# Cross attention of layer 3: score tiles in a ring of four PSUM banks one tile ahead, turned probabilities in two banks, exponentials last on ScalarE

## Chip, cores and metric

One core of one Trainium2 chip. The metric is the time of one execution on the device, in microseconds. The median of three runs of the kernel before is 3092.43 us (3085.84 to 3094.76).

## What is computed

The reference is a stream `x` of 2 x 1024 rows of 256, through four layers, each a gated cross attention to a context of 77 rows and a gated second part (sign network, mixture of experts, product-key experts, transformer block). The change is in the cross attention of layer 3 alone. Of it the reference says:

```python
xn = _layernorm(x, ln_gamma, ln_beta)
q = (xn @ w_q).reshape(B, SQ, NUM_HEADS, DIM_HEAD)
kv = context @ w_kv
k, v = jnp.split(kv, 2, axis=-1)
...
scores = jnp.einsum('bqhd,bkhd->bhqk', q * SCALE, k)
attn = jax.nn.softmax(scores, axis=-1)
out = jnp.einsum('bhqk,bkhd->bqhd', attn, v).reshape(B, SQ, INNER)
out = out @ w_out + b_out
return out * jnp.tanh(gate[0])
```

It is called as `x = x + jnp.tanh(g_xattn[3]) * _L3_xattn_ref(_layernorm(x), ctx_1024, ...)`, with 16 heads of 64.

## The kernel before

The program is a row of stages with a barrier of all engines between any two (`STAGES`, `Stage`); `cross_attention` (line 314) is the seventh of eight and runs for layer 3 only. The stage first calls `fold_context`, which multiplies queries' and keys' weights into one matrix `scores_w` of 256 x 1232 (16 heads of 77 keys) for each batch, and values' and output weights into `values_w` of 1232 x 256. The change doesn't touch it.

What is left runs over 16 tiles of 128 rows (`TILES`). Each engine has a program of its own, written out by hand; the order of its calls is the order of its work, and semaphores join the engines. For tile n:

- `turn_x(n)`, TensorE, L355: two transposes of the normalised rows into PSUM. `high_x(n)`, ScalarE, L421: two activations that apply the affine part and round to fp32r. `low_x(n)`, VectorE, L467 and L472: the same in full precision, and the remainder. `xT` has two buffers.
- `scores(n, bank)`, TensorE, L367: six products each into three banks, of 462, 462 and 308 columns (6, 6 and 4 heads).
- `centre(n)`, VectorE: row maximum of each head (L477), then scores minus maximum into `probs` (L483). `exponent(n)`, ScalarE, L429: one activation of 1232 columns in place. `normalise(n)`, VectorE: sums (L489), reciprocal (L490), product (L491), which gives `probs_ready`.
- `turn_probs(n, k)`, TensorE, L382: the ten transposes of the probabilities, as fills of 4, 4 and 2. `turned_probs(n, k)`, ScalarE: their copies to SBUF as `probsT`, L437 for the first two fills, L440 and L441 for the third.
- `attend(n)`, TensorE, L392: ten chunks of `probsT` times `values_w` (twenty matmul records). `add_up(n)`, VectorE, L497: adds to `g.x`, which gives `tile_done`.

The eight PSUM banks: scores of even tiles in 0 to 2, of odd ones in 3 to 5 (`SC`), turned probabilities in 6 (`PT`), and bank 7 (`OUT`) shared by attend's result in its first half and the turned x in its second. TensorE runs its scores two tiles ahead: between the fills of tile n stand the banks of `scores(n + 2, k)`, and `turn_x(n + 3)` after the first. Each fill waits until the copy of the fill before is done, as there is one bank. ScalarE's order for tile n is: copy of fill 0, `high_x(n + 3)`, `exponent(n + 1)`, copies of fills 1 and 2. VectorE's: `add_up(n - 1)`, `centre(n + 1)`, `low_x(n + 3)`, `normalise(n + 1)`.

Of the kernel before, what the change touches and what calls it, by code (L numbers as in the profile page):

```python
# [21 lines left out]
ALU = mybir.AluOpType  # L22
# [291 lines left out]
def cross_attention(nc, g, dram, layer):  # L314
# [3 lines left out]
    with ExitStack() as ctx:  # L318
# [15 lines left out]
        xT_psum_ready, xT_high, xT_whole_ready, xT_ready, scores_ready, centred, exp_done, probs_ready, pT_psum_ready, pT_ready, \  # L334
            y_ready, tile_done = (st.sem(n) for n in (
                "xT_psum_ready", "xT_high", "xT_whole_ready", "xT_ready", "scores_ready", "centred", "exp_done", "probs_ready",
                "pT_psum_ready", "pT_ready", "y_ready", "tile_done"))
        SC, PT, OUT = 0, 6, 7
# [3 lines left out]
        def score_banks(n):  # L342
            first = SC + 3 * (n % 2)
            return [(slice(0, 12), ps[:, first:first + 2, 0:HPB * NKEY].rearrange("p b (h k) -> p b h k", k=NKEY)),
                    (slice(12, 16), ps[:, first + 2:first + 3, 0:4 * NKEY].rearrange("p b (h k) -> p b h k", k=NKEY))]

        @block.tensor
        def _(pe):
            def turn_x(n):
                if 0 < n <= 3:  # L350
                    pe.wait_ge(xT_ready, n)
                if n > 3:
                    pe.wait_ge(tile_done, n - 3)
                for c in range(DC):
                    last = nc.tensor.transpose(ps[:, OUT, D + c * P:D + (c + 1) * P], xn[:, n, c * P:(c + 1) * P], g.ident[:])  # L355
                last.then_inc(xT_psum_ready, 1)

            def scores(n, bank):
                b = n // TB
                j, h0, heads = HEAD_BANKS[bank]  # L360
                cols = slice(h0 * NKEY, (h0 + heads) * NKEY)
                out = ps[:, SC + 3 * (n % 2) + j, 0:heads * NKEY]
                if bank == 0:
                    pe.wait_ge(xT_ready, n + 1)
                for c in range(DC):
                    for left, right in PASSES:
                        last = nc.tensor.matmul(out, xT[:, n % 2, left, c, :], scores_w[:, right, b, c, cols],  # L367
                                                start=(c + left + right == 0), stop=(full and (c, left, right) == (DC - 1, 0, 1)))
                if not full:
                    last = nc.tensor.matmul(out, ones[:], scores_b[:, b, cols], start=False, stop=True)  # L370
                if bank == 2:
                    last.then_inc(scores_ready, 1)

            def turn_probs(n, k):
                first, chunks = PT_FILLS[k]
                if 3 * n + k:
                    pe.wait_ge(pT_ready, 3 * n + k)
                flat_probs = probs[:, n % 2].rearrange("p h k -> p (h k)")
                for i in range(chunks):
                    c = first + i  # L380
                    w = P if c < HKC - 1 else HK_LAST
                    last = nc.tensor.transpose(ps[0:w, PT, i * P:(i + 1) * P], flat_probs[:, c * P:c * P + w], g.ident[:])  # L382
                last.then_inc(pT_psum_ready, 1)

            def attend(n):
                pe.wait_ge(pT_ready, 3 * n + 3)
                pe.wait_ge(xT_ready, min(n + 4, TILES))
# [10 lines left out]
            for n in range(2):  # L398
                for bank in range(3):
                    scores(n, bank)  # L400
                turn_x(n + 1)
            for n in range(TILES):
                pe.wait_ge(probs_ready, n + 1)
                for k in range(3):
                    turn_probs(n, k)
                    if n + 2 < TILES:
                        scores(n + 2, k)
                    if k == 0 and n + 3 < TILES:
                        turn_x(n + 3)
                attend(n)  # L410

        @block.scalar
        def _(act):
            def high_x(n):
                act.wait_ge(xT_psum_ready, n + 1)
                if n >= 2:
                    act.wait_ge(scores_ready, n - 1)
                for c in range(DC):
                    src, dst = ps[:, OUT, D + c * P:D + (c + 1) * P], xT[:, n % 2, 0, c, :]
# [6 lines left out]
            def exponent(n):  # L426
                act.wait_ge(centred, n + 1)
# [3 lines left out]
            def turned_probs(n, k):  # L431
# [4 lines left out]
                if k < 2:  # L436
                    last = nc.scalar.activation(probsT[:, n % 2, first:first + chunks, :].rearrange("p c n -> p (c n)"), ps[:, PT, :],  # L437
                                                ACT.Copy)
                else:
                    nc.scalar.activation(probsT[:, n % 2, 8, :], ps[:, PT, 0:P], ACT.Copy)  # L440
                    last = nc.scalar.activation(probsT[0:HK_LAST, n % 2, 9, :], ps[0:HK_LAST, PT, P:2 * P], ACT.Copy)  # L441
# [5 lines left out]
            high_x(2)  # L447
            exponent(0)
            for n in range(TILES):
                turned_probs(n, 0)  # L450
                if n + 3 < TILES:
                    high_x(n + 3)
                if n + 1 < TILES:
                    exponent(n + 1)
                turned_probs(n, 1)
                turned_probs(n, 2)

        @block.vector
        def _(dve):
            s = Steps(dve, steps_done)  # L460

            def low_x(n):
                src = ps[:, OUT, D:2 * D].rearrange("p (c n) -> p c n", c=DC)
# [2413 lines left out]
```

## Time and profile before

| | us |
|---|---|
| median of three runs | 3092.43 |
| the profiled execution | 3064.11 |
| its span, first to last instruction | 3062.3 |
| TensorE busy | 2585.5 (84%) |
| VectorE busy | 2054.4 (67%) |
| ScalarE busy | 1090.5 (36%) |
| granted TensorE clock, mean of the span | 0.922 |

The profile shows one execution. Engines are PE (TensorE matmul), PEld (its weight loads, which overlap), DVE (VectorE), ACT (ScalarE). L is a line of the kernel before. Times of single instructions are counted from the start of the span. Matmuls are pipelined: their recorded durations reach over the start of the next, so TensorE's work is better read from start to start. The granted clock is a share of 2.4 GHz: 1.00 is that, 0.50 is 1.2 GHz.

### The profile page before, as it was taken

To read this page: it belongs to the slowest core of one execution; us is meant where nothing else is said; L and a number is where in the kernel's file an instruction comes from. 1 tells how busy PE (TensorE), PEld (TensorE's weight loads), DVE (VectorE), ACT (ScalarE), POOL (GpSimd) and SP (SyncE) were. 2 spreads that over 40 slices of the span, in tenths; PEclk is the share of its full clock that TensorE was granted. 3 is DMA by queue.
4 is the path that set the end of the run, shared out by engine and by line. 5 is a ranking of instruction groups with operands and counts; after the bars stand their busy time and mean duration, and the time that the engine had idled before them with its cause. 6 is when DMAs were issued, how large, how long until landed. Compare 5 with 4: busy or idle time off the path is not lost. (4 is left out here: it accounts for less than half of the span.)

```text
span 3062.3 us, 57839 instructions
## 1 busy us (share of the span) xinstructions
PE 2585.5 (84%) x23817; PEld 2245.4 (73%) x23842; DVE 2054.4 (67%) x5600; ACT 1090.5 (36%) x2088; POOL 327.6 (11%) x310
## 2 busy tenths in 40 slices
PE   5997977999679699999999999967854688866994
PEld 4786866999668589899999989956742344456994
DVE  4334666777566598887888888765656566536774
ACT  2321533666335131222223222203313155533663
POOL 0002002444120000000000000010000000003552
PEclk8998987999889799999999999989988599978997
DMA  2000004555300300000000000010003100014664
GB/s 68 1 1 20 1 18 149 211 201 202 129 20 1 145 2 2 2 2 2 2 2 2 2 2 2 2 58 1 1 7 106 44 33 33 18 34 143 208 218 147
DMA packets 59680, 171.40 MB, mean 56 GB/s; under 512 B 14489, under 2 KB 40346, under 8 KB 53018
## 3 DMA queue, kind: packets, MB, share of 16 engines
q0 software_dynamic: 15456, 110.90, 10.4%
q1 hardware_dynamic: 43962, 56.80, 5.6%
q8 instruction: 189, 3.10, 0.4%
q14 instruction: 73, 0.60, 0.1%
HBM read 141.20 MB, written 26.21 MB: 55 GB/s over the span
## 5 line engine op out<-in xcount | busy, mean ns | idle before, releaser
L1657 PE MATMUL ps<-ex_xT,ex_parts 128*115 128x256 f32 (+1 forms) x2760 | 355.4, 285 | 19.4 <-DVE ex_parts L1745 16.0
L1657 PEld LDWEIGHTS ps<-ex_xT,ex_parts 128*115 128x115 f32 (+1 forms) x2760 | 338.1, 185 | 24.0 <-issue 19.9
L1919 PE MATMUL ps<-pk_valueT,pk_hot 128*64 128x32 f32 x8192 | 309.2, 263 | 0.7 <-ACT pk_valueT L2004 0.7
L1919 PEld LDWEIGHTS ps<-pk_valueT,pk_hot 128*64 128x64 f32 x8192 | 306.6, 154 | 2.7 <-ACT pk_valueT L2004 0.9
L1892 PE MATMUL ps<-pk_xT,pk_down 128*128 128x128 f32 x2048 | 254.0, 278 | 0.0
L2621 DVE TENSOR_REDUCE ah_partial<-ps 128x8 f32<-128x1024 f32 (+2 forms) x192 | 178.3, 954 | 95.5 <-PE ps L2495 93.0
L1892 PEld LDWEIGHTS ps<-pk_xT,pk_down 128*128 128x128 f32 x2048 | 239.0, 192 | 1.3 <-issue 0.5
L1929 PE MATMUL ps<-pk_up,pk_hidden 128*128 128x256 f32 x1024 | 223.8, 379 | 1.6 <-DVE pk_hidden L2116 1.6
L1929 PEld LDWEIGHTS ps<-pk_up,pk_hidden 128*128 128x128 f32 x1024 | 194.4, 190 | 34.2 <-issue 6.7
L1990 ACT ACTIVATE pk_hidden<-ps 128x512 f32<-128x512 f32 x128 | 77.1, 603 | 374.3 <-PE ps L1892 374.3
L1745 DVE TENSOR_TENSOR ex_parts<-mx_raw,ex_parts 128x690 fp32r<-128x690 f32 (+4 forms) x253 | 203.9, 852 | 4.7 <-ACT ex_parts L1700 3.8
L1700 ACT ACTIVATE ex_parts<-mx_raw 128x690 fp32r<-128x690 f32 (+4 forms) x253 | 177.1, 761 | 54.5 <-PEq L137 54.5
L2581 ACT ACTIVATE ah_probs<-ps 128x1024 f32<-128x1024 f32 (+1 forms) x160 | 145.2, 938 | 127.4 <-PE ps L2514 127.2
L1673 PE MATMUL ps<-ex_parts,ex_h_parts 115*128 115x256 f32 (+1 forms) x1380 | 183.2, 282 | 2.7 <-DVE ex_h_parts L1768 2.7
L2116 DVE TENSOR_TENSOR pk_hidden<-pk_hidden,ps 128x512 f32<-128x512 f32 x128 | 86.0, 682 | 138.5 <-PE ps L1919 138.0
L2097 DVE SCALAR_TENSOR_TENSOR pk_value<-pk_value,pk_least 128x512 f32<-128x512 f32 x256 | 175.3, 747 | 2.3
L1673 PEld LDWEIGHTS ps<-ex_parts,ex_h_parts 115*128 115x128 f32 (+1 forms) x1380 | 172.4, 190 | 3.1 <-DVE ex_h_parts L1768 3.1
L2092 DVE TENSOR_TENSOR pk_value<-pk_best,pk_sims 128x512 f32<-128x512 f32 x256 | 159.3, 684 | 0.1
L2107 DVE TENSOR_TENSOR pk_hot<-pk_numberT,pk_iota 128x1024 f32<-128x1024 f32 x128 | 153.3, 1218 | 0.0
L1906 PE MATMUL ps<-g_ident,pk_value 128*128 128x128 f32 x1024 | 138.7, 284 | 11.8 <-DVE pk_value L2097 11.8
L2004 ACT ACTIVATE pk_valueT<-ps 128x512 f32<-128x512 f32 x256 | 137.7, 602 | 15.5 <-PE ps L1906 15.2
L1906 PEld LDWEIGHTS ps<-g_ident,pk_value 128*128 128x128 f32 x1024 | 129.7, 194 | 12.2 <-DVE pk_value L2097 12.2
(379 smaller groups left out, 4425.9 us busy)
## 6 DMA issues: line engine op xcount, KB each, us to landing
ex_results<-result SPq DMA_DIRECT2D x32, 256.0 KB, 3.0
q_parts<-ph_qkT SPq DMA_DIRECT2D x12, 512.0 KB, 4.1
ah_q<-q_parts SPq DMA_DIRECT2D x32, 192.0 KB
normal<-rt_rows SPq DMA_DIRECT2D x2, 2048.0 KB, 7.5
pk_down<-in_L_ffn_down SPq DMA_DIRECT2D x1, 4096.0 KB, 17.9
pk_up<-in_L_ffn_up SPq DMA_DIRECT2D x1, 4096.0 KB
ah_k<-k_parts SPq DMA_DIRECT2D x16, 192.0 KB
g_x<-in_x SPq DMA_DIRECT2D x1, 2048.0 KB
```

The costliest lines, as they stand in the source:

```text
L1657: last = nc.tensor.matmul(ps[0:R, bank, j * SLOTS:(j + 1) * SLOTS], parts[:, b % 2, left, w:w + R], xT[:, b % 2, right, k, :], start=(k + ...
L1673: last = nc.tensor.matmul(ps[:, Y + n, 0:D], h_parts[0:R, u % 2, left, j * SLOTS + n * P:j * SLOTS + (n + 1) * P], parts[0:R, b % 2, right ...
L1700: nc.scalar.activation(parts[:, b % 2, 0, start:start + size], raw[:, b % 2, start:start + size], ACT.Copy)\
L1745: nc.vector.tensor_tensor(parts[:, b % 2, 1, start:start + size], raw[:, b % 2, start:start + size], parts[:, b % 2, 0, start:start + size ...
L1892: last = nc.tensor.matmul(ps[:, bank, n * P:(n + 1) * P], down[:, c, 4 * k + n, :], xT[:, t % 2, c, :], start=(c == 0), stop=(c == DC - 1))
L1906: last = nc.tensor.transpose(ps[:, bank, n * P:(n + 1) * P], value[:, half, :, :, 4 * own + n].rearrange("p h a -> p (h a)"), g.ident[:])
L1919: last = nc.tensor.matmul(ps[half * KEYS:(half + 1) * KEYS, W + n % WBUF, i * HALF:(i + 1) * HALF], hot[:, n % RING, i, :], valueT[:, half ...
L1929: last = nc.tensor.matmul(ps[:, Y, 0:D], hidden[:, j, :], up[:, j, :], start=(j == 0), stop=(j == HALF - 1))
L2092: last = nc.vector.tensor_tensor(value[:, half, h], ranked[:, h, 0, :].unsqueeze(2).broadcast_to([P, TOP, HALF]), keys[:, h].unsqueeze(1). ...
L2097: nc.vector.scalar_tensor_tensor(out=part, in0=part, scalar=least[:, h:h + 1], in1=part, op0=ALU.is_ge, op1=ALU.mult).then_inc(value_ready, 1)
L2107: nc.vector.tensor_tensor(hot[:, n % RING], tokens.unsqueeze(2).broadcast_to([P, CHUNK, KEYS]), iota[:].unsqueeze(1).broadcast_to([P, CHUN ...
L2621: return nc.vector.tensor_reduce(partial[:, n % 2, sort, :, p, t], src, AX_X, ALU.max)
```

## The change

- Scores go to a ring of four banks, 0 to 3: bank (3n + j) % 4 for part j of tile n (`score_bank`). TensorE runs them one tile ahead, not two: `scores(n + 1, 0)` and `(n + 1, 1)` before the fills of tile n, `(n + 1, 2)` and `turn_x(n + 2)` between fill 0 and fill 1. Nothing stands between fill 1, fill 2 and `attend(n)`. From the fifth bank on each waits for the subtraction that read the bank before.
- Turned probabilities alternate between banks 4 and 5 (`turned_bank`), and a fill waits for the copy of the fill before the last.
- Attend's result has bank 6 (`OUT`), the turned x bank 7 (`XB`). `turn_x` waits for `low_x` of the tile before, and `attend` no longer waits for `xT_ready`.
- ScalarE: copy 0, `high_x(n + 2)`, copies 1 and 2, and `exponent(n + 1)` last.
- VectorE: `centre` is split by bank, with one semaphore count for each bank (`scored`, `max_done`, `centred`): maxima of banks 0 and 1, subtractions of 0 and 1, maximum and subtraction of 2. At the start `centre(0)` stands before `low_x(1)`, and x is prepared for two tiles rather than three.

The diff, cut to its core (left out are the declarations of semaphores, the bank index in the remaining copies, and the branches for kernels without the affine part):

```diff
-        SC, PT, OUT = 0, 6, 7
+        SC, SCBUF, PT, OUT, XB = 0, 4, 4, 6, 7
...
-        def score_banks(n):
-            first = SC + 3 * (n % 2)
-            return [(slice(0, 12), ps[:, first:first + 2, 0:HPB * NKEY].rearrange("p b (h k) -> p b h k", k=NKEY)),
-                    (slice(12, 16), ps[:, first + 2:first + 3, 0:4 * NKEY].rearrange("p b (h k) -> p b h k", k=NKEY))]
+        def score_bank(n, j):
+            _, h0, heads = HEAD_BANKS[j]
+            return slice(h0, h0 + heads), ps[:, SC + (3 * n + j) % SCBUF, 0:heads * NKEY]
+
+        def turned_bank(n, k):
+            return PT + (3 * n + k) % 2
...
             def turn_x(n):
-                if 0 < n <= 3:
+                if n:
                     pe.wait_ge(xT_ready, n)
-                if n > 3:
-                    pe.wait_ge(tile_done, n - 3)
                 for c in range(DC):
-                    last = nc.tensor.transpose(ps[:, OUT, D + c * P:D + (c + 1) * P], xn[:, n, c * P:(c + 1) * P], g.ident[:])
+                    last = nc.tensor.transpose(ps[:, XB, c * P:(c + 1) * P], xn[:, n, c * P:(c + 1) * P], g.ident[:])
                 last.then_inc(xT_psum_ready, 1)
...
-            def scores(n, bank):
-                b = n // TB
...
-                out = ps[:, SC + 3 * (n % 2) + j, 0:heads * NKEY]
-                if bank == 0:
+            def scores(n, j):
+                fill = 3 * n + j
+                heads, out = score_bank(n, j)
+                cols = slice(heads.start * NKEY, heads.stop * NKEY)
+                if j == 0:
                     pe.wait_ge(xT_ready, n + 1)
+                if fill >= SCBUF:
+                    pe.wait_ge(centred, fill - SCBUF + 1)
                 for c in range(DC):
                     for left, right in PASSES:
...
-                if not full:
-                    last = nc.tensor.matmul(out, ones[:], scores_b[:, b, cols], start=False, stop=True)
-                if bank == 2:
-                    last.then_inc(scores_ready, 1)
+                        last = nc.tensor.matmul(out, xT[:, n % 2, left, c, :], scores_w[:, right, n // TB, c, cols],
+                                                start=(c + left + right == 0), stop=((c, left, right) == (DC - 1, 0, 1)))
+                last.then_inc(scored, 1)
...
-                if 3 * n + k:
-                    pe.wait_ge(pT_ready, 3 * n + k)
+                if 3 * n + k >= 2:
+                    pe.wait_ge(pT_ready, 3 * n + k - 1)
...
-                    last = nc.tensor.transpose(ps[0:w, PT, i * P:(i + 1) * P], flat_probs[:, c * P:c * P + w], g.ident[:])
+                    last = nc.tensor.transpose(ps[0:w, turned_bank(n, k), i * P:(i + 1) * P], flat_probs[:, c * P:c * P + w], g.ident[:])
                 last.then_inc(pT_psum_ready, 1)
 
             def attend(n):
                 pe.wait_ge(pT_ready, 3 * n + 3)
-                pe.wait_ge(xT_ready, min(n + 4, TILES))
...
-            for n in range(2):
-                for bank in range(3):
-                    scores(n, bank)
-                turn_x(n + 1)
+            for j in range(3):
+                scores(0, j)
+            turn_x(1)
             for n in range(TILES):
+                if n + 1 < TILES:
+                    scores(n + 1, 0)
+                    scores(n + 1, 1)
                 pe.wait_ge(probs_ready, n + 1)
-                for k in range(3):
-                    turn_probs(n, k)
-                    if n + 2 < TILES:
-                        scores(n + 2, k)
-                    if k == 0 and n + 3 < TILES:
-                        turn_x(n + 3)
+                turn_probs(n, 0)
+                if n + 1 < TILES:
+                    scores(n + 1, 2)
+                if n + 2 < TILES:
+                    turn_x(n + 2)
+                turn_probs(n, 1)
+                turn_probs(n, 2)
                 attend(n)
...
             def high_x(n):
                 act.wait_ge(xT_psum_ready, n + 1)
                 if n >= 2:
-                    act.wait_ge(scores_ready, n - 1)
+                    act.wait_ge(scored, 3 * (n - 1))
...
             def exponent(n):
-                act.wait_ge(centred, n + 1)
+                act.wait_ge(centred, 3 * n + 3)
...
             high_x(0)
             high_x(1)
-            high_x(2)
             exponent(0)
             for n in range(TILES):
                 turned_probs(n, 0)
-                if n + 3 < TILES:
-                    high_x(n + 3)
+                if n + 2 < TILES:
+                    high_x(n + 2)
+                turned_probs(n, 1)
+                turned_probs(n, 2)
                 if n + 1 < TILES:
                     exponent(n + 1)
-                turned_probs(n, 1)
-                turned_probs(n, 2)
 
...
+            def row_maxima(n, j):
+                dve.wait_ge(scored, 3 * n + j + 1)
+                heads, bank = score_bank(n, j)
+                nc.vector.tensor_reduce(row_max[:, heads], bank.rearrange("p (h k) -> p h k", k=NKEY), AX_X, ALU.max)\
+                    .then_inc(max_done, 1)
+
+            def subtract(n, j):
+                heads, bank = score_bank(n, j)
+                width = heads.stop - heads.start
+                dve.wait_ge(max_done, 3 * n + j + 1)
+                nc.vector.tensor_tensor(probs[:, n % 2, heads, :], bank.rearrange("p (h k) -> p h k", k=NKEY),
+                                        row_max[:, heads].unsqueeze(2).broadcast_to([P, width, NKEY]), ALU.subtract).then_inc(centred, 1)
+
             def centre(n):
-                dve.wait_ge(scores_ready, n + 1)
-                for heads, bank in score_banks(n):
-                    last = nc.vector.tensor_reduce(row_max[:, heads].rearrange("p (b h) -> p b h", b=bank.shape[1]), bank, AX_X, ALU.max)
-                s.link(last)
+                row_maxima(n, 0)
+                row_maxima(n, 1)
                 if n >= 2:
                     dve.wait_ge(pT_psum_ready, 3 * (n - 1))
-                for heads, bank in score_banks(n):
-                    wide = row_max[:, heads].rearrange("p (b h) -> p b h", b=bank.shape[1]).unsqueeze(3).broadcast_to(bank.shape)
-                    last = nc.vector.tensor_tensor(probs[:, n % 2, heads, :].rearrange("p (b h) k -> p b h k", b=bank.shape[1]), bank, wide,
-                                                   ALU.subtract)
-                last.then_inc(centred, 1)
+                subtract(n, 0)
+                subtract(n, 1)
+                row_maxima(n, 2)
+                subtract(n, 2)
...
             low_x(0)
+            centre(0)
             low_x(1)
-            centre(0)
-            low_x(2)
             normalise(0)
             for n in range(TILES):
                 if n:
                     add_up(n - 1)
                 if n + 1 < TILES:
                     centre(n + 1)
-                if n + 3 < TILES:
-                    low_x(n + 3)
+                if n + 2 < TILES:
+                    low_x(n + 2)
                 if n + 1 < TILES:
                     normalise(n + 1)
```

## Rows read from the trace of the kernel before

**Rows 1.** The page, its first line: span and instructions of the profiled execution.
```profile
span 3062.3 us, 57839 instructions
```

**Rows 2.** Time-ordered list, last two tiles: start us, us, engine, line, op, out<-in, count [idle <-releaser].
```profile
2267.51 0.60 PE L382 MATMUL ps<-g_ident,xa_probs 128*128 128x128 f32 x4
...
2271.11 6.27 PE L392 MATMUL ps<-xa_values_w,xa_probsT 128*128 128x256 f32 x20 [0.53 <-ACT xa_probsT L441]
2277.42 0.42 DVE L497 TENSOR_TENSOR g_x<-g_x,ps 128x256 f32<-128x256 f32 x1 [9.29 <-PE ps L392]
```

**Rows 3.** Time-ordered list of one tile in mid-stage.
```profile
2168.16 0.60 PE L382 MATMUL ps<-g_ident,xa_probs 128*128 128x128 f32 x4
...
2168.52 1.50 PE L367 MATMUL ps<-xa_scores_w,xa_xT 128*128 128x462 f32 x6
...
2169.86 0.38 PE L355 MATMUL ps<-g_ident,xa_xn 128*128 128x128 f32 x2
...
2170.08 0.60 PE L382 MATMUL ps<-g_ident,xa_probs 128*128 128x128 f32 x4
...
2170.28 0.81 ACT L421 ACTIVATE xa_xT<-ps,xa_affine 128x128 fp32r<-128x128 f32 x2 [0.88 <-PE ps L355]
...
2171.77 1.23 ACT L429 ACTIVATE xa_probs<-xa_probs 128x1232 f32<-128x1232 f32 x1 [0.69 <-DVE xa_probs L483]
...
2172.91 0.58 ACT L437 ACTIVATE xa_probsT<-ps 128x512 f32<-128x512 f32 x1
...
2173.54 0.44 PE L382 MATMUL ps<-g_ident,xa_probs 128*128 128x128 f32 x2 [1.60 <-ACT xa_probsT L437]
...
2173.73 1.09 PE L367 MATMUL ps<-xa_scores_w,xa_xT 128*128 128x308 f32 x6
2174.01 0.28 ACT L440 ACTIVATE xa_probsT<-ps 128x128 f32<-128x128 f32 x1 [0.53 <-PE ps L382]
2174.19 0.26 ACT L441 ACTIVATE xa_probsT<-ps 80x128 f32<-80x128 f32 x1
...
2174.66 4.48 PE L392 MATMUL ps<-xa_values_w,xa_probsT 128*128 128x256 f32 x20
2174.79 1.44 DVE L491 TENSOR_TENSOR xa_probs<-xa_probs,xa_row_sum 128x1232 f32<-128x1232 f32 x1
...
2178.98 0.60 PE L382 MATMUL ps<-g_ident,xa_probs 128*128 128x128 f32 x4
```

**Rows 4.** Waits of the stage, 2080 to 2275: who <- whom: us, times, longest.
```profile
PE ps L382 <- ACT xa_probsT L437: 26.5, 17, 3.4
```

**Rows 5.** Stretches: length, busy us of each engine, granted PE clock, DMA share, GB/s.
```profile
2168.16:2178.98 10.82, 9.22 (x52) 7.99 (x51) 7.54 (x11) 3.56 (x7) 0.00 (x0) 1.00 0.01 2
...
2098.00:2100.00 2.00, 0.00 (x0) 0.00 (x0) 0.99 (x1) 0.98 (x1) 0.00 (x0) 0.50 0.00 0
```

**Rows 6.** Groups by line and shape, 2080 to 2275: count, busy us, mean ns of one.
```profile
L477 DVE TENSOR_REDUCE xa_row_max<-ps 128x12 f32<-128x924 f32 x16 | 17.8, 1112 | 0.0
...
L477 DVE TENSOR_REDUCE xa_row_max<-ps 128x4 f32<-128x308 f32 x16 | 7.5, 468 | 0.0
```

**Rows 7.** Time-ordered list, start of the stage.
```profile
2084.40 5.02 PE L367 MATMUL ps<-xa_scores_w,xa_xT 128*128 128x462 f32 x18 [3.10 <-DVE xa_xT L472]
...
2091.76 3.61 PE L367 MATMUL ps<-xa_scores_w,xa_xT 128*128 128x462 f32 x18 [2.12 <-DVE xa_xT L472]
...
2096.45 1.28 ACT L429 ACT_TABLE_LOAD   x1
...
2102.27 1.11 PE L382 MATMUL ps<-g_ident,xa_probs 128*128 128x128 f32 x4 [6.67 <-DVE xa_probs L491]
...
2114.05 0.60 PE L382 MATMUL ps<-g_ident,xa_probs 128*128 128x128 f32 x4
```

**Rows 8.** Line 995, the exponential of layers 1 and 2: duration ns min/median/max, first and last start.
```profile
L995 ACT ACTIVATE xh_probs<-xh_probs x32: 1229/1230/1232, 304.4 to 1000.7; 128x1232 f32<-128x1232 f32 x32
L995 ACT ACT_TABLE_LOAD  x2: 1283/1283/1283, 296.7 to 871.5; - x2
```

More of the change, by code:

```diff
@@ L333, in cross_attention @@
         steps_done, constants = st.sem("steps_done"), st.sem("constants")
-        xT_psum_ready, xT_high, xT_whole_ready, xT_ready, scores_ready, centred, exp_done, probs_ready, pT_psum_ready, pT_ready, \
+        xT_psum_ready, xT_high, xT_whole_ready, xT_ready, scored, max_done, centred, exp_done, probs_ready, pT_psum_ready, pT_ready, \
             y_ready, tile_done = (st.sem(n) for n in (
-                "xT_psum_ready", "xT_high", "xT_whole_ready", "xT_ready", "scores_ready", "centred", "exp_done", "probs_ready",
+                "xT_psum_ready", "xT_high", "xT_whole_ready", "xT_ready", "scored", "max_done", "centred", "exp_done", "probs_ready",
                 "pT_psum_ready", "pT_ready", "y_ready", "tile_done"))
-        SC, PT, OUT = 0, 6, 7
+        SC, SCBUF, PT, OUT, XB = 0, 4, 4, 6, 7
         PT_FILLS = ((0, 4), (4, 4), (8, 2))
         block = st.block()
-        def score_banks(n):
-            first = SC + 3 * (n % 2)
-            return [(slice(0, 12), ps[:, first:first + 2, 0:HPB * NKEY].rearrange("p b (h k) -> p b h k", k=NKEY)),
-                    (slice(12, 16), ps[:, first + 2:first + 3, 0:4 * NKEY].rearrange("p b (h k) -> p b h k", k=NKEY))]
+        def score_bank(n, j):
[3 more added lines that the diff above has]
+            return PT + (3 * n + k) % 2
         @block.tensor
@@ L416, in high_x @@
                 if n >= 2:
-                    act.wait_ge(scores_ready, n - 1)
+                    act.wait_ge(scored, 3 * (n - 1))
                 for c in range(DC):
-                    src, dst = ps[:, OUT, D + c * P:D + (c + 1) * P], xT[:, n % 2, 0, c, :]
+                    src, dst = ps[:, XB, c * P:(c + 1) * P], xT[:, n % 2, 0, c, :]
                     if full:
@@ L436, in turned_probs @@
                 if k < 2:
-                    last = nc.scalar.activation(probsT[:, n % 2, first:first + chunks, :].rearrange("p c n -> p (c n)"), ps[:, PT, :],
+                    last = nc.scalar.activation(probsT[:, n % 2, first:first + chunks, :].rearrange("p c n -> p (c n)"), ps[:, turned_bank(n, k), :],
                                                 ACT.Copy)
                 else:
-                    nc.scalar.activation(probsT[:, n % 2, 8, :], ps[:, PT, 0:P], ACT.Copy)
-                    last = nc.scalar.activation(probsT[0:HK_LAST, n % 2, 9, :], ps[0:HK_LAST, PT, P:2 * P], ACT.Copy)
+                    nc.scalar.activation(probsT[:, n % 2, 8, :], ps[:, turned_bank(n, k), 0:P], ACT.Copy)
+                    last = nc.scalar.activation(probsT[0:HK_LAST, n % 2, 9, :], ps[0:HK_LAST, turned_bank(n, k), P:2 * P], ACT.Copy)
                 last.then_inc(pT_ready, 1)
@@ L462, in low_x @@
             def low_x(n):
-                src = ps[:, OUT, D:2 * D].rearrange("p (c n) -> p c n", c=DC)
+                src = ps[:, XB, 0:D].rearrange("p (c n) -> p c n", c=DC)
                 dve.wait_ge(xT_high, n + 1)
```

4 lines of the change are left out of this document (removed).

## Prediction

> **What bounds the kernel now.** The span is 3062.3 us [rows 1] and the change touches one stage of it, so I looked for that stage first: the last instruction of `cross_attention`, an `add_up`, ends at 2277.42 + 0.42 = 2277.84 [rows 2]. Between its barriers nothing overlaps with the stages around it, so what it loses or gains there the whole kernel loses or gains. Second view, the time-ordered list of one tile in mid-stage [rows 3]. One tile takes 2178.98 - 2168.16 = 10.82 us. TensorE's own work in it, from start to start: first turned fill 0.36, first score bank 1.34, the two x transposes 0.22, second fill again 0.36, second score bank again 1.34, third fill 0.19, third score bank 0.93, the product with the values 2178.98 - 2174.66 = 4.32. That is 9.06, which leaves a hole of 1.76 us per tile. Third view, the waits: the hole stands before the turned fills, released by ScalarE's copy of the fill before, 26.5 us in all [rows 4]. Why ScalarE is late is seen in the list of the tile [rows 3]: it holds `exponent(n+1)` (2171.77, 1.23 us) in front of the second copy, which therefore starts at 2172.91 though its fill had been written since 2170.7, and the one PSUM bank PT lets no third fill in before. VectorE is busy 7.54 us of the 10.82 and ScalarE 3.56 [rows 5]: neither is the bound. The stage is bound by TensorE plus this hole, and at both ends by latency.
>
> **Step 1, the steady tile.** I lay out the new order from the start of `turn_probs(n,0)` = 0, with the durations of [rows 3].
> TensorE: fill 0 at 0; `scores(n+1,2)` 0.36; `turn_x(n+2)` 1.29; fill 1 at 1.51; fill 2 at 1.87, for which bank PT must be free, and it is, since copy 0 ran 0.64 to 1.24. At 2.06 TensorE has nothing left but `attend(n)`, which needs all three copies. Before the change a score bank of 0.93 us stood there.
> ScalarE: `high_x(n+2)` starts 0.42 after the x transposes (2169.86 to 2170.28), at 1.71, and takes 0.81, to 2.52. Copy 1 starts at about 2.43, as successive activations overlap by some 0.1 (2171.77 + 1.23 against 2172.91), ends 3.01; the two pieces of copy 2 take 2174.19 + 0.26 - 2174.01 = 0.44 and end at 3.35. The weight load of the attend follows by 0.06, its first product some 0.15 later: 3.56. So the old hole of 1.76 goes, and a new one of 3.56 - 2.06 = 1.50 takes its place, behind ScalarE's x copy. That is the main point of this forecast: the exponential is off this path, but the cover over the last copies is gone too.
> After it: attend 4.32 to 7.88, two score banks 2.68 to 10.56. I take 10.6, a gain of 0.22 per tile. Bounds: 1.2 for the hole if copy 1 closes up perfectly behind `high_x`, and 1.8 if handovers cost 0.3 more; period 10.3 to 10.9.
>
> **Step 2, whether the probabilities are there in time.** `probs_ready(n+2)` must come before 10.6. VectorE: the larger row maximum goes from one instruction of 924 columns (1112 ns) into two of 462; by its 308 column form (468 ns) a column costs 1.045 ns and an instruction 0.146 us [rows 6]. The same for the subtraction: 0.3 us more work per tile, 7.8 of 10.6. In order: the maximum of bank 1, then two subtractions, end at about 2.1 (its scores landed at 0.2), maximum and subtraction of bank 2 at 3.1, `low_x` 1.2 more beside the exponential, which runs 3.35 to 4.58 right behind the copies. From the exponential's end to the end of the last `normalise` instruction it was 2174.79 + 1.44 - (2171.77 + 1.23) = 3.23 [rows 3]: ready at 7.8. So 2.8 us of slack cover the extra VectorE work, the later exponential, and the finer waits; if that cover were gone the extra 0.3 would cost 5 us over 16 tiles.
> The other added waits (`centred` before a score bank is reused, `tile_done` no longer holding `turn_x`) are satisfied several us early: bank (3n+j)%4 was last read one tile before. Nothing on the DMA queues is moved. Moving x into bank 7 alone and y into bank 6 costs nothing; it only drops attend's wait on `xT_ready`.
>
> **Step 3, the head.** Now the first fill starts at 2102.27 [rows 7], after six score banks, three x tiles, and `exponent(0)` behind `high_x(2)`. New: the scores of tile 0 run as now, 5.02 us from 2084.40 to 2089.4; `high_x(1)`, whose x transposes follow that burst, ends near 2090.5 (start of the transposes at 2089.26 by the score banks' times, then 0.42 + 0.81). VectorE no longer waits for the third bank: the last bank's six products are 0.93, so the maximum of bank 1 runs from 2088.6, the last subtraction ends near 2091.5. The table load of 1.28 us has to precede `exponent(0)`. In the trace's other stage with this construction the load started 7.7 us before its exponential [rows 8], thus before the wait, so I place it at 2090.5 to 2091.8, the exponential to 2093.0, ready 3.23 later at 2096.2. On TensorE `scores(1,0)` and `(1,1)` wait for `low_x(1)`. Now that step takes from 2090.5 to the second burst at 2091.76 [rows 7], 1.2 us; from 2091.5 on it ends at 2092.7, and the two banks end at 2095.4 at full clock. If the clock falls in the idle 3 us before, they lose at least what the first burst lost (5.02 - 3.61 = 1.4) and at most double their time: 2096.8 to 2098.1. I take 2097.0: 5.3 us earlier. The first tile then took 2114.05 - 2102.27 = 11.78, because TensorE had idled 6.7 us before the first `probs_ready` [rows 7] and its clock was 0.50 [rows 5]; with at most 1.6 us of idling before it, it takes the ordinary 10.6: 1.2 more.
> ScalarE: Activation LUTs, section "What ACT_TABLE_LOAD costs", in the Trainium skill, adds a drain of 1.38 us to the load; by it the first tile would come up to 1.4 us later. The trace doesn't agree: 2096.45 + 1.28 for the load + 1.23 + 3.23 is 2102.19, and the first fill started at 2102.27 [rows 7], so there is no room for a drain and I leave it out.
>
> **Step 4, the tail.** Tile 14 has no score banks after its attend. Without `turn_x` the copies end at 2.84, attend 3.05 to 7.4, and `probs_ready` at 7.6 is the later: 7.65 us. Last tile: fills at 0, 0.36 and, after copy 0, 1.29; copies to 2.19; attend from 2.40, 4.48 to its modelled end, `add_up` 0.42: 7.3 us. Before, the last tile took 2277.84 - 2267.51 = 10.3, with three fills one by one through a single bank and then an attend of 6.27 us instead of 4.48 because the clock had dropped [rows 2].
>
> **Sum.** 2097.0 + 14 x 10.6 + 7.65 + 7.3 = 2260.35 against 2277.84: 17.5 us. Of it 5.3 + 1.2 head, 13 x 0.22 = 2.9 steady, 8.1 tiles 14 and 15. The profiled execution took 3064.11 with its launch, 28.3 under the median of 3092.43; I can't see what the timed runs lose more, and nothing says that it lies here, so the microseconds are carried over as they are: 3092.4 - 17.5 = 3074.9. Bounds: hole 0.3 longer over 14 tiles 4.2, first tile 1.1 later, last attend at the low clock 1.9: 10.3 saved. The other way hole 0.3 shorter (4.2) and first tile at 2096.2 (0.8): 22.5 saved. With some 4 us for the median's own movement (the three runs span 9): 3065 to 3087, and 3089 to take in part of the second rival.
>
> **Rivals.**
> A, slower: the hole before attend costs the clock. A score bank breaks the transposes and the wait now; afterwards TensorE does no scores or attends from 1.29 to 3.56, 2.27 us, against 1.95 (1.76 and a fill) before. If the clock falls in each, attend takes 6.27 instead of 4.48 [rows 2], 15 x 1.8 = 27 more, net 27 - 17.5 = 9.5 slower, 3102, and it decides once such a stretch is enough for the chip to take the clock back. For it: before the first tile the clock read 0.50 between 2098 and 2100 [rows 5], some 3 us after TensorE's last product, so not much longer than the new stretch. Against: that idleness was unbroken, while here three turned fills and two x transposes stand in the stretch and leave only 1.5 us empty; and the old tile, with an empty hole of 1.76, longer than the new one, was granted 1.00 [rows 5]. TensorE: Matmul & The Clock Gate, section "Why this matters for your kernels", in the Trainium skill, warns of idle gaps between bursts of matmuls dropping the clock to half; that is this rival's rule, and the trace shows it for the longer gap only. 5%.
> B, no change that can be told: the ends give less than I think (first tile at 2098, slower clock in tile 0 by 1.2, last attend slow 1.9) and the steady hole is as long as the old, 3.6 more. 17.5 - 1 - 1.2 - 1.9 - 3.6 = 9.8, and a little more of it, or an unlucky median, comes under 0.3% (9.3 us; about what a measurement of this kernel can tell from no change). 3084. For it: the chain ScalarE x copy, copy, copy is really there. 18%.
> C, the change does all that its order suggests: no hole, period 9.06. That would be 14 x 1.5 = 21 more saved, 3054. Against it: nothing stands between fill 2 and attend to hide three activations. 2%.
> D, VectorE becomes the bound: only if the period fell under 8.1, which excludes it unless C holds; no chance of its own.
>
> **How the numbers follow.** Forecast 75%, A 5%, B 18%, C 2%. Faster by over 0.3%: 75 + 2 = 77%. Within: 17%. Slower: 6%, with a point taken from B for what the profile can't show.
>
> **What would show it.** Right: the fills' waits on ScalarE gone, in their place waits of attend's line on the copies of the third fill, about 1.3 to 1.6 us x 14 or more; fills' wait on `normalise` only in tiles 0 and 15; tile period 10.5 to 10.7; first fill near 2097; last `add_up` near 2260; granted clock 1.00 from the second tile on, and last attend at 4.5. Wrong: attends of 6 us in mid-stage (A); period 9.1 (C); first fill after 2099 or `probs` releasing fills in every tile.

## The result, and the profile after

| | before | after |
|---|---|---|
| median, 13 runs each | 3080.02 us (3063.4 to 3094.76) | 3054.53 us (3048.16 to 3074.48) |
| ratio, 95% interval | | 0.9931 [0.9908, 0.9954] |
| profiled execution | 3064.11 us, span 3062.3 | 3051.98 us, span 3050.2 |
| stage: first scores to end of last `add_up` | 193.44 us | 172.30 us |

The kernel is 0.7% faster, as the forecast said in direction, but its time lies below the forecast range of 3065 to 3089. The stage lost 21.14 us (17.5 were forecast), and 21.14 of 3080 is a ratio of 0.9931, just what was timed. The two medians differ by more, 25.5 us; the averages of the 13 runs each, 3080.0 and 3059.1, by 20.9. The profiled execution shows only 12.1 us less; where the other 9 went is shown at the end of this section.

One tile of the changed kernel in mid-stage, time-ordered list, same columns as [rows 3]:

```profile
2106.90 0.60 PE L380 MATMUL ps<-g_ident,xa_probs 128*128 128x128 f32 x4
...
2107.25 1.10 PE L368 MATMUL ps<-xa_scores_w,xa_xT 128*128 128x308 f32 x6
...
2108.19 0.38 PE L355 MATMUL ps<-g_ident,xa_xn 128*128 128x128 f32 x2
...
2108.41 0.82 PE L380 MATMUL ps<-g_ident,xa_probs 128*128 128x128 f32 x6
2108.61 0.81 ACT L421 ACTIVATE xa_xT<-ps,xa_affine 128x128 fp32r<-128x128 f32 x2 [0.48 <-PE ps L355]
...
2109.25 0.48 DVE L483 TENSOR_TENSOR xa_probs<-ps,xa_row_max 128x308 f32<-128x308 f32 x1
2109.31 0.59 ACT L437 ACTIVATE xa_probsT<-ps 128x512 f32<-128x512 f32 x1
...
2109.79 0.28 ACT L440 ACTIVATE xa_probsT<-ps 128x128 f32<-128x128 f32 x1
2109.95 0.28 ACT L441 ACTIVATE xa_probsT<-ps 80x128 f32<-80x128 f32 x1
2110.11 1.24 ACT L429 ACTIVATE xa_probs<-xa_probs 128x1232 f32<-128x1232 f32 x1
...
2110.28 4.59 PE L389 MATMUL ps<-xa_values_w,xa_probsT 128*128 128x256 f32 x20 [1.05 <-ACT xa_probsT L441]
...
2113.13 1.44 DVE L500 TENSOR_TENSOR xa_probs<-xa_probs,xa_row_sum 128x1232 f32<-128x1232 f32 x1
...
2114.51 2.89 PE L368 MATMUL ps<-xa_scores_w,xa_xT 128*128 128x462 f32 x12
...
2117.24 0.60 PE L380 MATMUL ps<-g_ident,xa_probs 128*128 128x128 f32 x4
```

A tile takes 2117.24 - 2106.90 = 10.34 us. The hole before the third fill is gone: fills 1 and 2 come in one burst of six. A new hole stands before attend, released by L441, the last copy, at the end of ScalarE's chain of x copy and the copies of fills 1 and 2. `probs` (L500) is ready at 2114.57, 2.7 us before the next fill 0.

The waits of the stage and the tile's stretch, where [rows 4] had the fills (L382) waiting 26.5 us for L437, and [rows 5] 7.54 us of VectorE (a window's columns are length; busy us of PE, PEld, DVE, ACT and POOL; granted PE clock; DMA share; GB/s):

```profile
PE ps L389 <- ACT xa_probsT L441: 16.0, 16, 1.1
...
PE ps L380 <- ACT xa_probsT L437: 0.3, 1, 0.3
```

```profile
2106.90:2117.24 10.34, 9.29 (x52) 8.19 (x51) 7.85 (x13) 3.33 (x7) 0.00 (x0) 1.00 0.01 2
```

The start and the end of the stage, against [rows 7] and [rows 2]:

```profile
2083.46 6.16 PE L368 MATMUL ps<-xa_scores_w,xa_xT 128*128 128x462 f32 x18 [3.10 <-DVE xa_xT L471]
...
2090.60 0.48 DVE L483 TENSOR_TENSOR xa_probs<-ps,xa_row_max 128x308 f32<-128x308 f32 x1
2090.70 1.28 ACT L429 ACT_TABLE_LOAD   x1
...
2091.99 1.23 ACT L429 ACTIVATE xa_probs<-xa_probs 128x1232 f32<-128x1232 f32 x1
...
2092.23 4.34 PE L368 MATMUL ps<-xa_scores_w,xa_xT 128*128 128x462 f32 x12 [2.39 <-DVE xa_xT L471]
...
2096.52 0.66 PE L380 MATMUL ps<-g_ident,xa_probs 128*128 128x128 f32 x4
...
2248.40 1.09 PE L380 MATMUL ps<-g_ident,xa_probs 128*128 128x128 f32 x8
...
2250.71 4.59 PE L389 MATMUL ps<-xa_values_w,xa_probsT 128*128 128x256 f32 x20 [0.53 <-ACT xa_probsT L441]
2255.34 0.42 DVE L506 TENSOR_TENSOR g_x<-g_x,ps 128x256 f32<-128x256 f32 x1 [6.37 <-PE ps L389]
```

The 21.1 us by place, from the starts of fill 0 in both lists: first scores to first fill 17.86 -> 13.06 (4.8); first tile 11.79 -> 10.38 (1.4); thirteen tiles 10.82 -> 10.32 (6.5); tile 14 12.84 -> 7.38 (5.5); last tile 10.33 -> 7.35 (3.0). Before the change the clock had dropped in tile 14 too, not only in the last one. TensorE waited 3.43 us before its third fill, and its attend took 6.41 us:

```profile
2261.26 6.41 PE L392 MATMUL ps<-xa_values_w,xa_probsT 128*128 128x256 f32 x20 [0.53 <-ACT xa_probsT L441]
```

And what the profiled execution gave back lies behind the stage, which the change doesn't touch: 784.5 us before, 794.4 after, 9.9 longer (the stages in front were 0.9 shorter). The same piece of work of stage 8, 290 us behind the stage's end, before and after:

```profile
2568.00:2596.00 28.00, 24.68 (x237) 12.56 (x240) 19.46 (x24) 15.87 (x18) 0.00 (x0) 1.00 0.12 43
```

```profile
2546.00:2574.00 28.00, 26.73 (x158) 13.36 (x160) 13.27 (x13) 10.99 (x13) 0.00 (x0) 0.51 0.11 43
```

The granted clock was 1.00 in one and 0.51 in the other, and 158 matmuls were recorded for 237: some 9.3 us of work not done in these 28. Such spells fall elsewhere in another execution of one kernel: the repeat of the changed kernel (run 9) had 1.00 there, but 0.79 for 0.82 in the 290 us ahead of it.

### The profile page after: what moved, and what is told of

It is laid out like the page before. It is cut to its first block and busy times, and to the rows that moved or that the text cites. A ratio compares the mean times of both kernels' runs of the same rounds, so it can differ in the third digit from the quotient of the medians.

```text
span 3050.2 us, 57884 instructions
## 1 busy us (share of the span) xinstructions
PE 2592.6 (85%) x23817; PEld 2251.0 (74%) x23842; DVE 2058.9 (68%) x5632; ACT 1087.5 (36%) x2088; POOL 330.4 (11%) x310
## 5 line engine op out<-in xcount | busy, mean ns | idle before, releaser
L1914 PE MATMUL ps<-g_ident,pk_value 128*128 128x128 f32 x1024 | 138.5, 284 | 11.9 <-DVE pk_value L2105 11.9
```

The lines of the kernel that those rows point to most:

```text
L1914: last = nc.tensor.transpose(ps[:, bank, n * P:(n + 1) * P], value[:, half, :, :, 4 * own + n].rearrange("p h a -> p (h a)"), g.ident[:])
```

## Experiments

The stage's time is read from each trace (first scores to the end of the last `add_up`), since the changed kernel's two traces agree in it to 0.9 us, while whole executions of one kernel spread over up to 31. A ratio is against the runs of the kernel before that were timed beside that variant. "Fill" is the first fill 0 after the first scores, "tile" the period in mid-stage.

| run | fill | tile | stage | ratio to before |
|---|---|---|---|---|
| before | 17.86 | 10.82 | 193.4 | |
| after | 13.06 | 10.32 | 172.3 | 0.9931 [0.9908, 0.9954] |
| after, again | 12.26 | 10.31 | 171.4 | 0.9900 [0.9863, 0.9936] |
| before, exponential last | 17.85 | 9.17 | 166.8 | 0.9896 [0.9846, 0.9945] |
| after, exponential early | 12.85 | 13.6 | 219.9 | one run, 3101.4 us |
| after, one bank | 13.00 | 10.97 | 183.2 | one run, 3075.5 us |
| after, x copy behind copies | 13.22 | 10.05 | 168.8 | one run, 3051.4 us |
| before, start alone | 16.94 | 10.82 | 193.1 | one run, 3087.3 us |
| after, score bank before attend | 12.83 | 9.73 | 164.6 | one run, 3045.8 us |
| before with three edits | 16.74 | 9.17 | 161.8 | 0.9899 [0.9858, 0.9940] |
| after, two score banks between | 13.22 | 9.38 | 162.4 | 0.9913 [0.9882, 0.9944] |

**1. The order of ScalarE alone, on the kernel before.**

```diff
                 turned_probs(n, 0)
                 if n + 3 < TILES:
                     high_x(n + 3)
-                if n + 1 < TILES:
-                    exponent(n + 1)
                 turned_probs(n, 1)
                 turned_probs(n, 2)
+                if n + 1 < TILES:
+                    exponent(n + 1)
```

> The kernel before with ScalarE's order alone changed: copies of fills 1 and 2 before exponent(n+1). Six score banks, one bank for turned probabilities, two tiles ahead as before. Theory (the order of the exponential makes the hole): the third fill no longer waits, since copy 1 ends 3.42 us after fill 0 and the fill comes at 3.62; attend comes at 4.74 with its copies done at 4.53; the exponential runs 4.45 to 5.68 and the probabilities are ready 3.23 later at 8.9, just ahead of TensorE's 9.06. Period 9.1 to 9.3 instead of 10.82, so the stage from its first scores to the last add_up takes 168 to 172 us (193.4 before, 172.3 after the change). Rival (the gain of the change is from its finer waits and the two banks): period stays within 0.2 of 10.82 and the stage within 3 us of 193.

Measured: period 9.17 us, stage 166.8. The rival falls. This one move takes 26.6 us off the stage, the whole change 21.1; the stage is even a little shorter than the 168 to 172 expected. Tile 14 goes from 12.84 to 8.13 by it, while the last tile stays at 10.31, with an attend of 6.21. TensorE in mid-stage:

```profile
2172.22 0.60 PE L382 MATMUL ps<-g_ident,xa_probs 128*128 128x128 f32 x4
2172.58 1.50 PE L367 MATMUL ps<-xa_scores_w,xa_xT 128*128 128x462 f32 x6
2173.91 0.38 PE L355 MATMUL ps<-g_ident,xa_xn 128*128 128x128 f32 x2
2174.13 0.60 PE L382 MATMUL ps<-g_ident,xa_probs 128*128 128x128 f32 x4
2174.49 1.50 PE L367 MATMUL ps<-xa_scores_w,xa_xT 128*128 128x462 f32 x6
2175.83 0.38 PE L382 MATMUL ps<-g_ident,xa_probs 128*128 128x128 f32 x2
2175.97 1.09 PE L367 MATMUL ps<-xa_scores_w,xa_xT 128*128 128x308 f32 x6
2177.00 4.56 PE L392 MATMUL ps<-xa_values_w,xa_probsT 128*128 128x256 f32 x20
2181.39 0.60 PE L382 MATMUL ps<-g_ident,xa_probs 128*128 128x128 f32 x4
```

No row has an idle time before it: every copy runs beside a score bank. The changed kernel's tile is 10.32 - 9.17 = 1.15 us longer. Most of that is the order of TensorE (two banks before the fills, nothing between the last fills and attend): run 8, which moves two score banks back between them, wins 0.94 of it.

**2. The exponential put back in front of the copies, on the changed kernel.**

```diff
                 turned_probs(n, 0)
                 if n + 2 < TILES:
                     high_x(n + 2)
-                turned_probs(n, 1)
-                turned_probs(n, 2)
                 if n + 1 < TILES:
                     exponent(n + 1)
+                turned_probs(n, 1)
+                turned_probs(n, 2)
```

> The changed kernel with the exponential put back before copies 1 and 2 on ScalarE. Theory: the copies wait for centred (2.85 us after fill 0) and for the exponential to 4.1, attend starts at 5.0 instead of 3.4; period 11.9 instead of 10.34, stage 196 us, slower than before the change. The empty stretch of TensorE grows to 2.9 us, so this run also tells whether the clock falls in such a stretch: if it does, attends of 6 us and a period over 13. Rival (the order of ScalarE matters little, the ring and the two banks make the gain): period under 10.8.

Measured: period 13.6 and stage 219.9, 26 us slower than before the change. The rival falls. The theory's 11.9 came out only in one tile (the twelfth, 11.91, attend 4.59 behind a hole of 2.64 us); in the others the second branch of its condition came true:

```profile
2168.32 6.27 PE L389 MATMUL ps<-xa_values_w,xa_probsT 128*128 128x256 f32 x20 [2.63 <-ACT xa_probsT L441]
```

```profile
2166.80:2168.50 1.70, 0.18 (x1) 0.19 (x2) 1.47 (x3) 1.46 (x4) 0.00 (x0) 1.00 0.00 0
2168.50:2170.20 1.70, 1.70 (x7) 1.42 (x7) 1.63 (x3) 0.00 (x0) 0.00 (x0) 0.77 0.00 0
2170.20:2171.90 1.70, 1.70 (x6) 1.35 (x5) 0.49 (x1) 0.00 (x0) 0.00 (x0) 0.50 0.00 0
```

With 2.63 us empty before it (3.67 without scores or attends), the clock falls soon after attend has begun, and attend takes 6.27 us for 4.59. So rival A of the prediction is a real mechanism of this stage: behind a hole of 1.05 us by the same column the clock stayed at 1.00, behind one of 2.63 it fell in 14 of 15 tiles. The section "Why this matters for your kernels" of TensorE: Matmul & The Clock Gate, in the Trainium skill, warns that idle gaps between bursts of matmuls put the clock back to half. This run agrees in kind, at 1.7 us a tile, though its holes are somewhat shorter than the gaps that the section names.

**3. One bank for the turned probabilities, on the changed kernel.**

```diff
-            return PT + (3 * n + k) % 2
+            return PT
...
-                if 3 * n + k >= 2:
-                    pe.wait_ge(pT_ready, 3 * n + k - 1)
+                if 3 * n + k:
+                    pe.wait_ge(pT_ready, 3 * n + k)
```

> The changed kernel with one bank for the turned probabilities and the old wait of each fill for the copy before. Theory: fill 2 waits for copy 1 (end at 3.0), its copies end at 3.96 instead of 3.33, attend starts 0.65 later; period 11.0 instead of 10.34, stage 172.3 + 15 x 0.65 + 0.6 at the end = 183 us. Rival (the second bank is hidden): period 10.3, stage 172.

Measured 10.97 and 183.2, as expected. The third fill now waits, and its copies after it:

```profile
2165.28 0.44 PE L380 MATMUL ps<-g_ident,xa_probs 128*128 128x128 f32 x2 [0.95 <-ACT xa_probsT L437]
2166.24 4.59 PE L389 MATMUL ps<-xa_values_w,xa_probsT 128*128 128x256 f32 x20 [0.53 <-ACT xa_probsT L441]
```

Within the one-tile order the second bank is worth 10.9 us; in run 1, with score banks between the fills, one bank was enough in mid-stage, though not in the last tile (run 7).

**4. ScalarE's x copy behind the three copies, on the changed kernel** (`high_x(n + 2)` moved behind `turned_probs(n, 2)`).

> The changed kernel with high_x(n+2) moved behind the three copies on ScalarE. Theory (the new hole before attend ends with ScalarE's x copy plus copies): copy 1 starts when fill 1 has landed, 2.15, copies end at 3.08 instead of 3.33, period 10.1 instead of 10.34, stage 168.7 us; only 0.25, since the two copies then wait for TensorE's transposes. Rival (high_x isn't on the path): period unchanged.

Measured 10.05 and 168.8: `high_x` is on the path, with the small weight expected. Hole 0.79 in the column where it was 1.05.

**5. One score bank moved in front of attend, on the changed kernel.**

```diff
                 turn_probs(n, 0)
-                if n + 1 < TILES:
-                    scores(n + 1, 2)
                 if n + 2 < TILES:
                     turn_x(n + 2)
                 turn_probs(n, 1)
                 turn_probs(n, 2)
+                if n + 1 < TILES:
+                    scores(n + 1, 2)
                 attend(n)
```

> The changed kernel with TensorE's order after fill 0 turned: x transposes, fills 1 and 2, then the third score bank, then attend. Theory (what is left of the hole is ScalarE's high_x and copies with nothing of TensorE's beside them): the score bank of 0.93 covers copies, high_x starts 0.9 us earlier, attend starts 2.83 after fill 0 with its copies instead of 3.38; period 9.8 instead of 10.34 and stage 164 us. Rival (attend waits for something else, such as tile_done): period stays above 10.2.

Measured 9.73 and 164.6. Attend starts 2.78 us after fill 0 (2.83 expected), the period is within 0.1 us of the forecast, and the rival falls. A hole of 0.2 us is left.

**6. The start alone, on the kernel before** (`centre(0)` before `low_x(1)`, `low_x(2)` after `normalise(0)`, `exponent(0)` before `high_x(2)`).

> The kernel before with the start of the stage alone changed: centre(0) before low_x(1) and low_x(2) after normalise(0) on VectorE, exponent(0) before high_x(2) on ScalarE. Theory (the head is a term of its own, latency of centre, table load, exponential, normalise): first fill 13.3 to 14.9 us after the first scores instead of 17.86, the tile period stays at 10.82, the clock doesn't stay at half for the first tile, so that it takes some 11 us for 11.8; stage 193.4 - 4 - 1 = 188 us. Rival (the head's gain needs the one-tile lead, since TensorE must first do three score banks more): first fill after 16.5.

The theory failed, the rival held: first fill at 16.94, stage 193.1, nothing won. TensorE and VectorE:

```profile
2103.05 6.24 PE L367 MATMUL ps<-xa_scores_w,xa_xT 128*128 128x462 f32 x18 [4.02 <-DVE xa_xT L472]
2109.13 0.38 PE L355 MATMUL ps<-g_ident,xa_xn 128*128 128x128 f32 x2
2109.34 0.60 PE L382 MATMUL ps<-g_ident,xa_probs 128*128 128x128 f32 x4
```

```profile
2104.95 1.44 DVE L491 TENSOR_TENSOR xa_probs<-xa_probs,xa_row_sum 128x1232 f32<-128x1232 f32 x1
```

The probabilities are ready at 2106.4, but three score banks of tile 1 stand first. They begin late, after 4 us of idling, run at a granted clock of 0.50, and fill 0 follows them without a gap. So moving the start alone wins nothing as long as TensorE must do all scores of tile 1 first. But the two-tile lead isn't the whole of the 3.9 us to the changed kernel: 1.9 of them are that the second burst begins 10.65 us after the first scores and not 8.77, since `centre(0)` here waits for all three banks and `low_x(1)` stands behind it. The other 2.0 lie between that start and fill 0 (6.29 for 4.29 us). No run takes the centring by banks alone.

**7. The kernel before with three edits**: that of run 1, that of run 6, and fills 1 and 2 of the last two tiles in score banks, which are free then.

```diff
+        def turned_bank(n, k):
+            return PT if n < TILES - 2 or k == 0 else SC + 3 * (n % 2) + k - 1
...
-                if 3 * n + k:
+                if 3 * n + k and (n < TILES - 2 or k == 0):
                     pe.wait_ge(pT_ready, 3 * n + k)
```

> The kernel before with three edits: exponential last on ScalarE; the start as in the run of the head alone; and for the last two tiles fills 1 and 2 in banks of their own, the score banks that are free by then. Expected if the terms add up: first fill 14 us after the first scores, first tile 9.9, then 9.17 a tile, 8.8 and 8.1 for the two tiles without scores (VectorE and the exponential bound them), last tile 7.1 instead of 10.3: stage 158 us, 35 less than before the change and 14 less than the changed kernel; time ratio to before 0.9885. If head and order fight over ScalarE or VectorE: stage above 163.

Stage 161.8, not 158: neither the 158 nor the "above 163". The miss is in the start alone (16.74 for 14, first tile 10.96 for 9.9), where run 6 had already shown 16.94. Period 9.17 and tiles of 8.79, 8.13 and 7.19 at the end came as expected; 7.19 was 10.31 in run 1, by the free banks. This is the shortest stage measured, 31.6 us under before; that of run 8 is only 0.6 longer, which one trace each can't tell apart.

**8. Two score banks between the fills, on the changed kernel**: fill 0, x transposes, fill 1, `scores(n+1,1)`, fill 2, `scores(n+1,2)`, attend, and `centre` bank by bank.

> The changed kernel with two of the three score banks moved: fill 0, x transposes, fill 1, scores(n+1,1), fill 2, scores(n+1,2), attend; one bank before the fills; centre by single banks. Theory (copies and x copy need about 2.3 us of TensorE's work beside them): copies done at 3.2, attend due at 3.4 without a hole; then VectorE is the next limit, since scores of bank 1 land at 2.5 and bank 2 at 3.6: subtraction done 4.8, exponential to 6.0, probabilities 9.26. Period 9.2 to 9.4 (10.34 in the changed kernel), first fill 12.5 us after the first scores since only four score banks stand before it, last tile 7.35, stage 155 to 159 us; ratio to before 0.987. Rival (the later scores bind VectorE's chain harder than that): period above 9.6, stage above 162, no better than the order alone.

Period 9.38, within the forecast, but stage 162.4 for 155 to 159: first fill 13.22 for 12.5, the first tile 10.79, and tile 14 took 9.15, as VectorE's chain begins later in it. One score bank fewer before the first fill won nothing there. In mid-tile fill 0 now waits for VectorE's probabilities, what rival D of the prediction named, at a period that the prediction had placed lower (8.1). D had counted VectorE's busy time; here that is 7.86 of 9.38 us, and the limit is the chain from the last score bank over centring, exponential and normalisation:

```profile
2175.93 0.66 PE L380 MATMUL ps<-g_ident,xa_probs 128*128 128x128 f32 x4 [0.16 <-DVE xa_probs L501]
```

**9. The changed kernel again.**

> The changed kernel once more, unchanged, beside the kernel before on this chip. If the gain is all in the stage, the ratio is again near 1 - 21/3080 = 0.993, the stage takes 172.3 us again to 0.3, and the part behind the stage varies by 10 to 30 us between executions with the granted clock, for either kernel. Rival (the change also moves the clock of the stages behind): the part behind the stage is systematically longer than in the kernel before.

Stage 171.4, 0.9 less, where 0.3 had been expected; 0.8 of it is the start (first fill 12.26), tiles took 10.31. The start:

```profile
2079.21 5.36 PE L368 MATMUL ps<-xa_scores_w,xa_xT 128*128 128x462 f32 x18 [3.10 <-DVE xa_xT L471]
...
2087.54 2.78 PE L368 MATMUL ps<-xa_scores_w,xa_xT 128*128 128x462 f32 x12 [2.76 <-DVE xa_xT L471]
...
2091.46 0.66 PE L380 MATMUL ps<-g_ident,xa_probs 128*128 128x128 f32 x4 [1.14 <-DVE xa_probs L500]
```

The first burst took 5.36 us for 6.16, as the clock rose earlier in it. The second ran at full clock, 2.78 for 4.34, although TensorE had idled longer before it. And the piece of stage 8 that ran at 0.51 in the first profile:

```profile
2541.00:2569.00 28.00, 23.37 (x254) 12.06 (x252) 20.93 (x27) 16.46 (x21) 0.00 (x0) 1.00 0.12 44
```

Behind the stage the changed kernel took 794.4 and here 789.4 us, its five variants 791 to 807. The only profile of the kernel before has 784.5, its three variants 785.4, 786.6 and 800.0. So the seven traces of the changed order average 796 us there and the four of the old one 789. The rival, a stretch behind the stage that is systematically longer, is neither shown by so few traces nor excluded to some us; the ratios 0.9931 and 0.9900, whose intervals both hold the 0.9931 that the stage alone gives, speak against a loss there. The four timed variants can't be told apart by their ratios; their order is the traces'.

## Why the prediction was right and where it was wrong

- **The place and the mechanism, right.** The old hole went, a new one came before attend behind ScalarE's x copy and copies, released by the last copy. Start to start it was 2110.28 - (2108.41 + 0.55) = 1.32 us (0.55 for the two fills), forecast 1.50. Run 4 shows that `high_x` is on its path, run 5 that a score bank covers it, and run 1 that only ScalarE's order had made the old one.
- **The level, wrong, and most of the miss.** Forecast 3074.9, measured 3054.5, 20.4 under. The failing step is the end of "Sum": "the microseconds are carried over as they are: 3092.4 - 17.5". Of 13 runs the median before is 3080.02, so 12.4 us were the median of three runs standing high. The allowance of "some 4 us for the median's own movement" was too small for a kernel whose runs spread over 31 us, and the profiled execution at 3064.11, 28 below, had said so. With 3080.02 in place of 3092.43 the range would have been 3053 to 3077 and would just hold the 3054.53. The spread goes with the clock: the 13 timed runs of the changed kernel have a mean granted clock of 0.920 to 0.922 where they took 3048 to 3053 us, and 0.910 to 0.914 where they took 3065 to 3074. In which stage each of them lost it isn't shown; for the profiled pair it is stage 8 (9 to 10 us).
- **The size of the gain, low by 3.6 us.** The term of step 1, "its first product some 0.15 later: 3.56. ... attend 4.32", was too long. After a wait the first product stands at its weight load (2110.28 beside 2110.27), 0.15 was added for nothing, and attend took 2114.51 - 2110.28 = 4.23 from there; whether the 4.32 already held that lead-in isn't shown. Attend so began at 3.38 and ended at 7.61, the two banks took 2.73 (2.68 forecast), and 10.56 had been rounded up to 10.6. The mean tile was 10.32: 13 x 0.28 = 3.7 us. The other terms: first fill 13.06 (12.6 forecast, counted from the first scores), first tile 10.38 (10.6), tile 14 7.38 (7.65), last tile 7.35 (7.3).
- The remaining 4.4 us of the 20.4 lie between the difference of the medians, 25.5, and that of the stages, 21.1: inside the interval, and the medians' own, since the averages differ by 20.9. So 3054.5 stands beside the 3054 of rival C by chance: C's period of 9.06 did not come, 10.32 did.
- **Step 2, right.** VectorE 7.85 us of a tile (7.8 forecast), `probs` ready 7.7 after fill 0 (7.8), slack 2.7.
- **Step 3, near in the number, wrong in what bounds the fill.** It took the score banks to end last (2097.0) and the probabilities 0.8 before them (2096.2). The second burst did run at a low clock, 4.34 us for twelve products where the twelve in mid-stage take 2.89; in run 9 it ran at full clock, and the first fill then waited 1.14 us for the probabilities. In all seven traces of the changed order the first fill comes 6.9 us after the recorded end of the first burst, whether the second burst takes 2.1, 2.8 or 4.3 us. So the chain behind the first burst bounds it, through centring, exponential and normalisation, and it moves with that burst, which took 5.36 to 6.33 us as the clock rose early or late. The forecast had taken the 5.02 of a single execution. That 12.6 came so near 13.06 and 12.26 is luck in part.
- **The table load, right.** It began at 2090.70, before the last subtraction ended (2091.08), so it was issued ahead of the wait of its exponential, which followed its end by 0.01 us. The drain of 1.38 us that the Trainium skill's page ScalarE: Activation LUTs adds in its section "What ACT_TABLE_LOAD costs" isn't in this trace either: the activation before the load ends 0.02 us ahead of it.
- **Step 4, right.** 8.4 us at the last two tiles, 8.1 forecast; the last attend at full clock, 4.59 for 6.27. By runs 1 and 7, ScalarE's order is what tile 14 gains by, and free banks for the fills what the last tile gains by.
- **Rivals.** A did not happen, but run 2 shows it at 2.63 us of hole (3.67 without scores or attends, for 2.1 in the change). B fell: of its four terms only the late first fill came half true. C did not happen in the change, but its argument "nothing stands between fill 2 and attend" is what runs 1, 5 and 8 undid, with 9.17, 9.73 and 9.38. I had the row that shows it: in [rows 3] the third score bank covers the copies, and moving the exponential alone would have kept it there.

## What to carry to other kernels

When an engine waits at a hand-over, first see what the releasing engine holds in front of it: here moving one activation behind three short copies was worth 27 us of a stage of 193, and the whole change, which adds new banks and a new order of TensorE to that move, 21. If work of the engine that bounds the stage is moved away from a hand-over, say what then stands beside the copies, because a bank taken from there opens a hole of its own. And don't hang an absolute time on the median of three runs when one more execution of the same kernel lies 28 us off; forecast the difference, and let the range hold the spread.

## What the runs showed of the hardware

- Holes of 2.63 us before attend, once per 13.6 us, with TensorE otherwise busy, went with half clock in 14 of the 15 tiles that had them (attend 6.27 us in the one shown), and in one tile the clock held behind 2.64 us (run 2). A hole of 1.05 us every 10.3 us never did, nor one of 1.60 us every 10.8 in mid-stage [rows 3].
- The length of one hole doesn't settle it: the same second burst of the changed kernel ran at 0.53 to 0.62 after 2.39 us of idling in one execution, and at 1.00 after 2.76 us in another.
- A burst that starts after a wait is not longer than one in the stream: attend took 4.23 us from start to next start after the wait, 4.32 without.
- A stretch of 28 us of stage 8, with the same work, ran at a granted clock of 1.00 in one execution and 0.51 in another, some 9 us of the total.
- On ScalarE a table load of 1.28 us ran ahead of the wait of its activation and cost that activation 0.01 us (2090.70 to 2091.98, exponential at 2091.99).
